# A recommendation tower: ten tables instead of seven read by one-hot matmuls, and TensorE work placed between the two halves of the pair products

**Profiler page.** How to read it: one execution, slowest core, us unless ns; L and a number is a source line. 1 busy time by engine, 2 the same in 40 slices (tenths; PEclk the granted TensorE clock), 3 DMA queues, 4 the chain that set the end, 5 groups by cost and what they waited for, 6 DMA issues and landing times.

```text
span 121.7 us, 3677 instructions
## 1 busy us (share of the span) xinstructions
PE 100.5 (83%) x1524; PEld 82.7 (68%) x1524; DVE 66.1 (54%) x178; ACT 68.3 (56%) x182; POOL 76.6 (63%) x86
## 2 busy tenths in 40 slices
PE   4969899999998997859997679997384698656993
PEld 4924767876675786859886479786274695555990
DVE  6899999999999979700129800105670010378011
ACT  4082067995967429983549953435776224657101
POOL 5777787777777777676777767677777762000000
PEclk9995589999999999999999958999959999976999
DMA  2999979572273722121222212121221211000000
GB/s 45 291 248 229 254 182 240 122 239 81 74 226 102 215 56 69 44 65 49 58 54 50 65 43 65 43 70 47 51 58 49 65 43 43 11 5 0 5 0 1
DMA packets 5983, 11.12 MB, mean 91 GB/s; under 512 B 2589, under 2 KB 3101, under 8 KB 5950
## 3 DMA queue, kind: packets, MB, share of 16 engines
q1 hardware_dynamic: 3502, 5.83, 18.5%
q0 software_dynamic: 2464, 5.05, 16.0%
HBM read 10.73 MB, written 0.00 MB: 88 GB/s over the span
## 4 chain that ended last, share of the span: by engine, by line
POOL 52%; issue 20%; PE 16%; DMA 6%; DVE 3%; POOLq 1%; ACT 1%
POOL emb L299 52%; PE mlp L610 9%; DMA emb<-in_tbl,ids_sb 4%; PE gram L582 2%; PE mlp L625 2%; DVE pairs L342 2%; DMA ids_sb<-in_ids 2%; PE tp L537 1%; POOLq L119 1%; PE tp L625 1%; DVE pairs L337 1%; PE mlp L636 1%; ACT vecT L376 0%; ACT h2T L404 0%; DVE y L514 0%
## 5 line engine op out<-in xcount | busy, mean ns | idle before, releaser
L299 POOL DMA_INDIRECT emb<-in_tbl,ids_sb x77 | 75.1, 976 | 23.8 <-issue 22.6
L564 PE MATMUL gram<-one_hot,hot_part 125*128 125x512 f32 (+1 forms) x112 | 31.2, 427 | 1.7 <-DVE hot_part L476 1.0
L376 ACT COPY vecT<-tp 128x384 f32<-128x384 f32 (+3 forms) x36 | 23.0, 691 | 11.9 <-PE tp L537 11.8
L564 PEld LDWEIGHTS gram<-one_hot,hot_part 125*128 125x128 f32 x112 | 21.5, 202 | 9.7 <-DVE hot_part L476 2.9
L468 DVE TENSOR_SCALAR one_hot<-hot_rel 125x512 fp32r<-125x512 f16 (+1 forms) x56 | 25.7, 459 | 1.8
L610 PE MATMUL mlp<-pairs,w_pair 128*128 128x128 f32 x160 | 20.7, 289 | 3.5 <-ACT pairs L342 1.6
L610 PEld LDWEIGHTS mlp<-pairs,w_pair 128*128 128x128 f32 x160 | 19.9, 205 | 4.2 <-issue 4.2
L582 PE MATMUL gram<-vecT 128*32 128x26 f32 x1024 | 14.5, 197 | 6.4 <-issue 5.5
L582 PEld LDWEIGHTS gram<-vecT 128*32 128x32 f32 x1024 | 12.2, 112 | 8.8 <-issue 7.3
L537 PE MATMUL tp<-ident,emb 128*128 128x128 f32 x77 | 13.4, 286 | 5.4 <-DMA emb<-in_tbl,ids_sb 5.4
L510 DVE TENSOR_SCALAR h1T<-mlp 128x256 f32<-128x256 f32 x4 | 1.7, 424 | 28.3 <-PE mlp L610 28.3
(11 more groups left out here) (40 smaller groups left out, 53.9 us busy)
## 6 DMA issues: line engine op xcount, KB each, us to landing
hot_tab<-in_tbl SPq DMA_DIRECT2D x7, 448.0 KB
emb<-in_tbl,ids_sb POOLq DMA_INDIRECT x77, 2.8
w_dense<-in_W_top SPq DMA_DIRECT2D x2, 256.0 KB
w<-in_W_top SPq DMA_DIRECT2D x1, 512.0 KB
hot_tab<-in_tbl SPq DMA_DIRECT2D x7, 52.0 KB
dense<-in_r_dense_features SPq DMA_DIRECT2D x1, 256.0 KB, 9.4
w_pair<-in_W_top SPq DMA_DIRECT2D x5, 10.0 KB
pairs<-w_pair SPq DMA_DIRECT2D x2, 40.0 KB
```

Of the source, the lines that this page charges most:

```text
L299: nc.gpsimd.indirect_dma_start(emb[:, t % 2, COLD.index(f), :], None, tables[f], bass.IndirectOffsetOnAxis(ids_sb[:, t, f:f + 1], 0)).then ...
L376: last = nc.scalar.copy(vecT[:, t * P:(t + 1) * P, slot:slot + n].rearrange("p b s -> p s b"), tp[(t * NQ + q) % 2][:, at:at + n, :])
L564: last = nc.tensor.matmul(hot_psum(k), hot_part[:, k % 2, part, c, :], one_hot[:, k % 2, c, looked_up(k)], start=(part, c) == steps[0], st ...
```

**Starting point.**

| what | value |
|---|---|
| time, median of 3 runs | 124.73 us (123.51 to 124.97) |
| profiled execution | 123.52 us, of which the span is 121.7 us |
| TensorE matmul busy | 100.5 us (83%) |
| VectorE busy | 66.1 us (54%) |
| ScalarE busy | 68.3 us (56%) |
| GpSimd busy | 76.6 us (63%) |
| granted TensorE clock, mean | 0.93 |

**Computes.**

```python
e = stack([tbl_f[ids[:, f]] for f in range(26)], axis=1)   # 512 x 26 x 128
sd = einsum('bfd,bd->bf', e, dense)                        # 26 dot products per sample
ss = einsum('bfd,bgd->bfg', e, e)
pairs = ss[:, iu, ju]                                      # the 325 pairs f < g
h = concatenate([dense, sd, pairs, dense], axis=1)         # 512 x 607
h = maximum(h @ W_top1 + b_top1, 0)                        # 512 x 512
h = maximum(h @ W_top2 + b_top2, 0)                        # 512 x 256
y = h @ W_top3                                             # 512 x 1
```

**Modification.** Tables 2, 0 and 1 are looked up for tiles 1 to 3, and table 4 for tiles 2 and 3. Gathers go from 20 + 3 x 19 = 77 to 20 + 17 + 16 + 16 = 69. The three added lookups have ten row chunks each in place of eight. The order of the lists is written out by hand: second-layer matmuls of a tile stand between the two halves of the next tile's pair products, in a bank of PSUM that is free there; lookups 6 to 9 are spread over tiles 0 and 1. VectorE copies the dense features to a contiguous `denseT`, and takes the first transposed group of tiles 2 and 3 and the second layer's bias and maximum of tiles 0 to 2. The row offset of the one-hot index is a bias of ScalarE; before, it was an extra row of a matmul. ScalarE clears `w1_pair`; VectorE did it before. The warm-up matmuls go from 10 to 3.

```diff
-HOT_FEATURES = [25, 24, 14, 11, 7, 3, 2]
+HOT_FEATURES = [25, 24, 14, 11, 7, 3, 2, 0, 1, 4]
+HOT_FROM = [0, 0, 0, 0, 0, 0, 1, 1, 1, 2]
...
+    HOT_BANK = [0, 1, 2, 3, 2, 3, 2, 3, 0, 1]
+    HOT_PAIRS = [0, 0, 0, 0, 0, 0, 0, 0, 1, 2]
     LOADS = 4
-    RELS = 3
-    WARM = 10
-    NH = len(HOT)
-    NF = NH - len(LATE)
-    COLD = [f for f in range(F) if f not in HOT or f in LATE]
-    SLOTS = [[21, 22, 23, DENSE], [17, 18, 19, 20], [12, 13, 15, 16], [8, 9, 10], [4, 5, 6], [1, 2], [0]]
-    NQ = len(SLOTS)
-    LONE_GROUP = NQ - 2
-    assert len(SLOTS[LONE_GROUP]) < 4 and set(LONE) <= set(SLOTS[0] + SLOTS[1])
-    AFTER = [[], [0], [1], [2, 3], [4, 5], [6]]
-    assert len(AFTER) == NF and sum(AFTER, []) == list(range(NQ))
-    assert sorted(sum(SLOTS, [f for f in HOT if f not in LATE])) == list(range(NV))
+    RELS = 5
+    ROWS_AHEAD = [0, 7, 14]
+    WARM = 3
+    PAUSE = 1
...
+    SLOTS = [[21, 22, 23, DENSE], [17, 18, 19, 20], [12, 13, 15, 16], [8, 9, 10], [4, 5, 6], [0, 1, 2]]
...
+    LONE_GROUP = [5, 3, 3, 3]
...
+        denseT = sb("denseT", [P, 2, P])
...
             for k in range(LOADS):
+                if k == LOADS - 1:
+                    sp.dma_start(dense[:], r_dense_features.rearrange("(p t) d -> p t d", t=NT)).then_inc(dense_in, 16)
                 load_hot(k)
-            sp.dma_start(dense[:], r_dense_features.rearrange("(p t) d -> p t d", t=NT)).then_inc(dense_in, 16)
             sp.wait_ge(w1_zero, 1)
             row = D + F
             for i in range(NK):
-                if i % 5 == 2 and LOADS + i // 5 < NH:
-                    load_hot(LOADS + i // 5)
+                if i in ROWS_AHEAD:
+                    load_hot(LOADS + ROWS_AHEAD.index(i))
...
+        def one_hot_of(k, c):
+            return one_hot[:, k % 2, c * wide(k):(c + 1) * wide(k)]
...
+        def free_bank(t, g):
+            return gram[(t * NG + g) % BANKS][:].rearrange("p g x -> p (g x)")
         def h2_psum(t, n):
-            return tp[1][:, 0] if t == NT - 1 and n else mlp[0][:, 2 + n]
-        y_psum = mlp[1][0:1, 2]
+            return tp[n][:, 0] if t == NT - 1 else free_bank(t, 0)[:, n * P:(n + 1) * P]
+        def y_psum(t):
+            return mlp[1][0:1, 2] if t == NT - 1 else free_bank(t, 1)[0:1, 0:P]
...
                 act.wait_ge(rel_done, k + 1)
                 if k >= RELS:
-                    act.wait_ge(one_hot_set, HC * (k - RELS + 1))
-                nc.scalar.copy(hot_rel[:, k % RELS, cols], rel_psum(k)).then_inc(rel_set, 1)
+                    act.wait_ge(one_hot_set, ONES_BY[k - RELS + 1])
+                if k == 0:
+                    act.wait_ge(row_off_set, 2)
+                at = int(HCS[k] != HCS[0])
+                nc.scalar.activation(hot_rel[:, k % RELS, 0:wide(k)], rel_psum(k), ACT.Identity,
+                                     bias=row_off[:, at:at + 1]).then_inc(rel_set, 1)
...
+            nc.scalar.dma_start(ids_rows[:], ids_cols).then_inc(ids_rows_in, 16)
             act.wait_ge(filling_set, 1)
             nc.scalar.activation(idle[:], filling[:, 0:1], ACT.Identity)
+            nc.scalar.activation(w1_pair[:].rearrange("p c n -> p (c n)"),
+                                 filling[:].to_broadcast([P, NC * H1]), ACT.Copy, scale=0.0).then_inc(w1_zero, 1)
             relative(0)
+            split_high(0)
             relative(1)
             for k in range(NF):
                 split_high(k + 1)
+                relative(k + 2)
                 if k > 0:
                     looked_out(k - 1)
             looked_out(NF - 1)
+            relative(8)
+            relative(9)
+            split_high(7)
+            pairs_out(0, 0)
+            slots_out(1, 0)
+            hot_out(6)
+            pairs_out(0, 1)
+            slots_out(1, 1)
+            split_high(8)
+            hot_out(7)
+            slots_out(1, 2)
+            h1_out(0)
+            hot_out(8)
+            slots_out(1, 3)
+            slots_out(1, 4)
+            split_high(9)
+            pairs_out(1, 0)
+            pairs_out(1, 1)
+            slots_out(2, 1)
+            hot_out(9)
+            slots_out(2, 2)
+            h1_out(1)
+            slots_out(2, 3)
+            slots_out(2, 4)
...
+            spread_of(0, 2)
             dve.wait_ge(ids_rows_in, 16)
             nc.vector.tensor_copy(ids_half[:], ids_rows[:]).then_inc(ids_half_set, 1)
-            nc.vector.memset(w1_pair[:], 0.0).then_inc(w1_zero, 1)
+            spread_of(2, NH)
...
+            def dense_of(t):
+                wait_vec(dve, GROUPS_BY[t] + 1)
+                if t >= 2:
+                    dve.wait_ge(mlp1_done, 2 * (t - 1))
+                nc.vector.tensor_copy(denseT[:, t % 2, :], vecT[:, t * P:(t + 1) * P, DENSE]).then_inc(denseT_set, 1)
...
+            def h2_out(t):
+                dve.wait_ge(mlp2_done, N2 * (t + 1))
+                if t == 0:
+                    dve.wait_ge(w23_in, 48)
+                for k in range(N2):
+                    nc.vector.tensor_scalar(h2T[:, k, turn(t)], h2_psum(t, k), b2[:, k:k + 1], 0.0,
+                                            ALU.add, ALU.max).then_inc(h2_set, 1)
...
+            for k in range(NF):
+                one_hots(k)
+                split_low(k)
+            dense_of(0)
+            lone_product_of(0)
+            one_hots(6)
+            split_low(6)
+            one_hots(7)
+            split_low(7)
+            pairs_out(0, 0)
+            dve.wait_ge(wd_in, 32)
+            nc.vector.tensor_tensor(w1_sum[:], w1_dense[:, 0], w1_dense[:, 1], ALU.add).then_inc(wsum_set, 1)
+            pairs_out(0, 1)
+            dense_of(1)
+            lone_product_of(1)
+            one_hots(8)
+            split_low(8)
+            h1_out(0)
+            one_hots(9)
+            split_low(9)
+            pairs_out(1, 0)
+            slots_out(2, 0)
+            h2_out(0)
+            pairs_out(1, 1)
+            dense_of(2)
+            lone_product_of(2)
+            y_out_of(0)
+            h1_out(1)
+            pairs_out(2, 0)
+            slots_out(3, 0)
+            h2_out(1)
+            pairs_out(2, 1)
+            dense_of(3)
+            lone_product_of(3)
+            y_out_of(1)
+            h1_out(2)
+            pairs_out(3, 0)
+            h2_out(2)
+            pairs_out(3, 1)
+            y_out_of(2)
+            h1_out(3)
+            y_out_of(3)
...
                     pe.wait_ge(rel_set, NH)
                     pe.wait_ge(wsum_set, 1)
-                    pe.wait_ge(vec_set, 1)
+                pe.wait_ge(denseT_set, t + 1)
                 for n in range(N1):
                     nc.tensor.matmul(h1_psum(n // 2)[:, n % 2], w1_sum[:, n * P:(n + 1) * P],
-                                     vecT[:, t * P:(t + 1) * P, DENSE], start=n % 2 == 0, stop=False,
+                                     denseT[:, t % 2, :], start=n % 2 == 0, stop=False,
...
+            relative(8)
+            relative(9)
+            grams(0, 0)
+            transposes(1, 0)
+            look_up(6)
+            grams(0, 1)
+            transposes(1, 1)
+            look_up(7)
             layer1_dense(0)
+            transposes(1, 2)
+            layer1_pairs(0, 0)
+            look_up(8)
+            transposes(1, 3)
+            transposes(1, 4)
+            layer1_pairs(0, 1)
+            grams(1, 0)
+            transposes(2, 0)
+            layer2(0, (0,))
+            layer2(0, (1,))
+            grams(1, 1)
+            transposes(2, 1)
+            look_up(9)
+            layer1_dense(1)
+            transposes(2, 2)
+            layer1_pairs(1, 0)
+            transposes(2, 3)
+            transposes(2, 4)
+            layer3(0)
+            layer1_pairs(1, 1)
+            grams(2, 0)
+            transposes(3, 0)
+            layer2(1, (0,))
+            layer2(1, (1,))
+            grams(2, 1)
+            transposes(3, 1)
+            layer1_dense(2)
+            transposes(3, 2)
+            layer3(1)
+            layer1_pairs(2, 0)
+            layer1_pairs(2, 1)
+            transposes(3, 3)
+            transposes(3, 4)
+            grams(3, 0)
+            layer1_dense(3)
+            layer2(2, (0,))
+            layer2(2, (1,))
+            grams(3, 1)
+            layer3(2)
+            layer1_pairs(3, 0)
+            layer1_pairs(3, 1)
+            layer2(3, (0, 1))
+            layer3(3)
```

More of the change, by code:

```diff
@@ L68, in dlrm_tower @@
     LONE_ROW = ONE + 1
[L72 to L75, removed]
+    HOT = HOT_FEATURES
+    NH = len(HOT)
+    NF = HOT_FROM.count(0)
+    HP = 125
+    HCS = [tables[f].shape[0] // HP for f in HOT]
+    HC = max(HCS)
+    assert all(tables[f].shape[0] == HP * n <= 2048 for f, n in zip(HOT, HCS)) and HCS == sorted(HCS)
+    assert HOT_FROM == sorted(HOT_FROM) and HOT_FROM[-1] <= 2
@@ new lines, in dlrm_tower @@
+    WARM = 3
+    PAUSE = 1
+    ONES_BY = [sum(HCS[:k]) for k in range(NH + 1)]
+    FROM = {f: HOT_FROM[k] for k, f in enumerate(HOT)}
+    COLD = [f for f in range(F) if FROM.get(f, NT) > 0]
```

(122 more changed lines are left out.)

161 lines of the change are left out of this document (66 added, 95 removed).

**Forecast.** TensorE was taken as the bound: first pair products near 40 us, about 56 us of work and a 19 us tail give 115 us; VectorE stalls of 5 to 6 make 120.5, plus 1.8 outside the span 122.3 us, range 117 to 127.

**After the run.** The edit cost 4.3% of the run time.

The changed kernel takes 130.24 us (median of 4, 129.11 to 131.17), where the kernel before took 124.75 us beside it. The ratio is 1.043, with a 95% interval from 1.031 to 1.055: slower. Its profiled execution took 130.73 us, with a span of 128.7 us. All ratios here leave out executions over 1.5% above the fastest of their kernel, which the medians include.

The account below looks back on a forecast made before the run.

Parts of the forecast that it names:

- The gathers: GpSimd, late in the kernel: 8 gathers fewer at 1.28 us save 10 us, the last lands near 91 us, no longer the bound.
- The work of the added lookups: On TensorE: three more lookups, two of 20 matmuls at 7.7 us and one 256 wide at about 2.6, together 10.3 us.
- The stalls: VectorE's one-hots and splits ahead of its first pair copies, and its wait for layer 1 of tile 0: 5 to 6 us.
- the strongest way to a slower kernel: Tiles 0 and 1: VectorE's and TensorE's lists wait for each other, stalls 11 us, time 127.5 us; no chance of its own.
- The work at TensorE: From the first pair products, tiles 0 to 2: about 56 us of TensorE work, which gives 96 us.
- the sum: Whole kernel: start near 40 us, TensorE work 56, tail about 19, stalls 5 to 6, 1.8 outside the span: 122.3 us.
- The start and the end: Start: 1.5 to 3 us gained, first pair products near 40 us; end: tail of about 19 us with tile 2's second layer.

**Why the prediction missed.**

I forecast 122.3 us, in a range from 117 to 127. The measured time is 130.24 us, and the kernel before took 124.75.

**The main cause** is the engine work that readies the three added lookup tables, not the matmuls that use it: 10 one-hots and a split for each on VectorE, and the high part on ScalarE. Put back into a kernel that had only a tenth of it, it cost 9.8 us, more than the whole loss of 5.5 us; the matmuls put back on top of it cost 0.5. The lower clock behind the waits that this work causes is part of the 9.8: the mean granted clock fell from 0.956 to 0.932 between the two profiled executions. The price in steps, each as the distance from the kernel before in the same comparison:

| kernel | time, us | from the kernel before | step |
|---|---|---|---|
| new order, seven tables, 77 gathers | 127.27 | +2.7 | the order: +2.7 |
| ten tables, the last three cut to a tenth, 69 gathers | 116.28 | -8.3 | 8 gathers fewer: -11.0 |
| the same, full table loads | 119.10 | -4.9 | the loads: +3.4 |
| the same, full one-hots, high parts and splits | 128.93 | +5.0 | VectorE and ScalarE: +9.8 |
| the change, with the matmuls too | 130.24 | +5.5 | TensorE: +0.5 |

The steps depend on the order in which they are put back: with VectorE's work in place, TensorE's matmuls fall into its waits, which is why they cost so little. The first and the last step are near the noise. No run took VectorE's part and ScalarE's apart; for the three tables VectorE was busy 16.0 us with one-hots and splits and ScalarE 3.8 us with high parts, and the waits behind them are put down to VectorE.

**The gathers.** I said that 8 gathers fewer save 10 us and that the last lands near 91 us. The last was issued at 91.8 us, where it was issued at 100.2, and with almost free lookups the saving was 11.0 us. This was right, though part of the 11.0 us is clock. In the changed kernel the gathers' early end brings nothing to the end of the kernel: the last transposes of tile 3 run at 107.7 us, where TensorE gets to them.

**The work of the added lookups.** I had 10.3 us more on TensorE; the lookups' matmuls went from 31.2 to 41.7 us busy, 10.5 us more, and at the full clock the three are 3.84, 3.84 and 2.64 us, 10.3 together. The size was right and the place was wrong. I put this on TensorE's path and added VectorE as a stall of 5 to 6 us. In tiles 0 and 1 it was VectorE's list, taking turns with TensorE's, that set the pace. VectorE has 18.45 us of work in tile 0 for 7.72, and the turns are these: the pair copies wait behind the eighth table, the ninth table behind the pair copies, layer 1 behind the ninth table, the tenth behind layer 1, and the pair copies of tile 1 behind the tenth. With nine tenths of the three tables' matmuls taken out, tile 1's pair products still started at 69.19 us, for 69.08.

**The stalls, the step that failed.** I had TensorE's own work set the pace from the first pair products on, with 5 to 6 us of stalls on top, all from VectorE. From the pair products of tile 0 to those of tile 3 TensorE stood 11.3 us of 68.0. The trace puts 5.5 us of that down to VectorE (pair copies of tiles 1 and 2, and a split), 1.8 us to ScalarE's copies to `vecT`, and 3.68 us are the gap in tile 0 that came with the table loads. These times can't be taken as separate prices. VectorE's list had no idle time over 0.3 us from 49.10 to 63.72 us, and the second half of the ninth table's matmuls waited for its split until 63.77 us, so a shorter gap would have become, at least in part, a longer wait for VectorE. I had named this course, the two lists waiting for each other with stalls of 11 us, as the strongest way to a slower kernel and judged it less likely. Its time, given as 127.5 us, is 127.8 by my own terms, and still 2.4 us short of the measured one.

**The work at TensorE.** I had said 56 us for this stretch, and TensorE was busy 56.7. That agreement is luck. The 56.7 us hold at least 4.4 us of lower clock: 5.29 us for 3.84 in the eighth table's matmuls, 3.89 for 2.40 and 6.13 for 4.70 in layer 1 of tiles 1 and 2. At the full clock the work was about 52 us, an estimate from these rows, so I had some 4 us too much work and no clock, and the two errors cancel.

**What the sum left out: the clock and the loads.** It had no term for the clock, though the kernel before had shown the cost too (3.97 us for 2.40 in half of layer 1 of tile 1, at 0.60). Behind waits of 2.85, 2.31 and 2.62 us for the pair copies TensorE was granted 0.61, 0.75 and 0.73 of its clock of 2.4 GHz, that is, it ran in part at 1.2 GHz; layer 1 of tile 3 took 6.28 us for 4.70. Ten filler matmuls in each of these waits, with VectorE's work all in place, brought the kernel from 130.24 to 125.22 us, within about 1% of the kernel before (ratio 1.009); of that, 4.1 us lie behind the first filler in the profiled executions. It had no term for the table loads either: the eighth stood behind all 35 loads of first-layer weights and bias in SyncE's list, went out from 35.49 to 35.99 us and came in at 47.8 us. ScalarE, next in line for it, stood 5.83 us. With the full loads alone put back the kernel took 3.4 us more.

The Trainium skill, "TensorE: Matmul & The Clock Gate", section "HAM oscillation — how this bites in real kernels", describes a kernel in which each wait for data brings the clock down, so that the next tile's matmuls begin at the lower rate. This trace agrees in kind, with 0.61 to 0.75 behind its three waits, though waits of the same length in other kernels here were followed by the full clock (see the last section).

**The start and the end.** I expected 1.5 to 3 us from the start and measured 1.3: the first one-hots began at 5.71 us for 7.01, and the first pair products at 41.3 for 42.6. But layer 1's dense part of tile 0, 1.91 us on TensorE, stood ahead of the pair products in the kernel before and stands behind them now, so part of the 1.3 us can be work that was moved, not saved. The tail of about 19 us was 19.4, with 1.6 us of it clock.

The miss of the span, 128.7 for 120.5 us, is then 1.3 us at the start of the pair products (41.3 for 40), 5.8 of stalls (11.3 for 5.5), 0.7 of TensorE's busy time (with the 4.4 us of clock in it, and the work too high by nearly as much) and 0.4 in the tail.

**What to carry to other kernels.**

A change that frees one engine is worth the distance to the next limit, and that limit is a chain across engines, each with its list in order: walk the lists of every engine that the new work touches, here VectorE's, rather than add up the busiest one. Work that is readied on another engine in line (one-hots, splits) delays what stands behind it in that list, even where its busy share is 54% before the change. A wait on TensorE can cost more than its length when the matmuls behind it run at the lower clock (here 1.4 to 1.6 us more, each time); cheap filler matmuls in a wait of known length test this with one edit.

**What the runs showed of the hardware.**

**A gap without a wait, under DMA load.** In the middle of the second half of tile 0's pair products TensorE stood for 3.68 us in the changed kernel, put down to "issue". The DMA queues in the stretch from 43 to 52 us of it:

```profile
DMA  9999999789999998989898999999998756842200
GB/s 223 182 155 187 237 246 241 178 218 278 232 209 200 232 250 114 178 168 191 114 260 232 300 278 215 260 330 229 301 279 233 188 151 174 211 151 91 60 23 23
...
q8 instruction: 1, 0.02, 0.8%
q14 instruction: 1, 0.01, 0.4%
```

The gap came after the same 60 records of pair products in all five kernels that load the three tables in full (2.90, 3.14, 3.68, 3.84 and 4.22 us), and it was not there in the two that load none or a tenth of them. So the gap of about 3 us or more comes from the loads. Shorter gaps put down to "issue" stand in other places with the DMA queues nearly idle, as one of 1.99 us late in the kernel before, and no run shows their cause. For the long gap the likely way is that TensorE's next instructions, which also come by DMA, wait behind the table rows; the trace has two packets of the instruction queues in that stretch, but doesn't say which of them TensorE waited for, and no run took the two apart.

**The clock doesn't fall after each such wait.** A wait of 2.71 us for the pair copies of tile 3 was followed by layer 1 in 4.70 us in two kernels (the lookups cut to a tenth, and the one with 2 of 20 matmuls) and in 6.33 us in two others (the changed kernel with two table loads moved earlier, and the cut lookups with full loads). For tile 2 a wait of 2.31 us was followed by 6.13 us in the changed kernel and by 4.70 us with the two loads moved earlier. And in the kernel before 20 records took 3.97 us, at 0.60, behind a wait of only 0.73 us. So the length of the wait just ahead doesn't settle it, and two kernels can differ by more than 1 us from the clock alone. No run timed what decides it.
